# GpSimd makes the last quarter of each expert input weight's low part in a four-layer transformer kernel

**Trace summary.** How to read it: one execution, slowest core, us unless ns; L and a number is a source line. 1 busy time by engine, 2 the same in 40 slices (tenths; PEclk the granted TensorE clock), 3 DMA queues, 4 the chain that set the end, 5 groups by cost and what they waited for, 6 DMA issues and landing times.

```text
span 2057.5 us, 33125 instructions
## 1 busy us (share of the span) xinstructions
PE 1603.7 (78%) x10588; PEld 1486.5 (72%) x10588; DVE 1444.0 (70%) x2914; ACT 878.0 (43%) x1701; POOL 505.0 (25%) x596
## 2 busy tenths in 40 slices
PE   3886399998488788885764988984797289999993
PEld 3776398988477777774564988884687189999993
DVE  4875777775787466666347777775875669898985
ACT  2441356664234222222213666651342157666761
POOL 2431134443142100000001333332432113323221
PEclk9996699999699689997756999997898589999997
DMA  2001376764300200000014766653001247666654
GB/s 72 1 0 42 121 232 206 236 207 140 101 0 1 77 21 0 0 0 0 1 41 144 228 213 206 210 186 106 11 0 42 97 167 242 212 222 211 249 193 141
DMA packets 152994, 235.66 MB, mean 115 GB/s; under 512 B 18280, under 2 KB 120828, under 8 KB 152892
## 3 DMA queue, kind: packets, MB, share of 16 engines
q1 hardware_dynamic: 141660, 203.74, 30.3%
q0 software_dynamic: 11232, 30.69, 4.5%
HBM read 210.66 MB, written 23.72 MB: 114 GB/s over the span
## 4 chain that ended last, share of the span: by engine, by line
PE 52%; DVE 22%; issue 13%; POOL 5%; DMA 4%; ACT 3%; SPq 1%; DVEq 0%; POOLq 0%; ACTq 0%
PE psum L1382 10%; PE psum L1384 10%; PE psum L1383 10%; PE psum L1822 3%; PE psum L1823 3%; PE psum L1824 3%; PE psum L901 3%; DVE w_parts L1611 3%; POOL probs L486 3%; DVE h_parts L1643 2%; DVE x L1750 2%; PE psum L562 2%; PE psum L2032 1%; DMA arena<-xn_scratch,ids_now 1%; PE psum L913 1%
## 5 line engine op out<-in xcount | busy, mean ns | idle before, releaser
L1382 PE MATMUL psum<-xT_parts,w_parts 128*128 128x256 f32 x1024 | 310.1, 303 | 70.7 <-DVE xT_parts L1625 50.7
L1383 PE MATMUL psum<-xT_parts,w_parts 128*128 128x256 f32 x1024 | 305.5, 298 | 0.0
L1384 PE MATMUL psum<-xT_parts,w_parts 128*128 128x256 f32 x1024 | 304.9, 298 | 0.0
L1382 PE MATMUL psum<-w_parts,h_parts 128*128 128x256 f32 x936 | 272.5, 291 | 3.3 <-DVE w_parts L1619 3.3
L1382 PEld LDWEIGHTS psum<-xT_parts,w_parts 128*128 128x128 f32 x1024 | 213.5, 209 | 77.2 <-issue 67.3
L1384 PE MATMUL psum<-w_parts,h_parts 128*128 128x256 f32 x936 | 265.3, 283 | 0.0
L1383 PE MATMUL psum<-w_parts,h_parts 128*128 128x256 f32 x936 | 265.2, 283 | 0.0
L1611 DVE TENSOR_TENSOR w_parts<-arena,w_parts 128x512 fp32r<-128x512 f32 x368 | 236.5, 683 | 32.8 <-ACT w_parts L1492 32.7
L1492 ACT CAST w_parts<-arena 128x512 fp32r<-128x512 f32 x368 | 210.4, 625 | 111.0 <-DMA arena<-in_L_ffn_gate_w 38.1
L1503 ACT CAST w_parts<-arena 128x512 fp32r<-128x512 f32 x276 | 163.0, 625 | 148.1 <-PE psum L1384 124.6
L1383 PEld LDWEIGHTS psum<-xT_parts,w_parts 128*128 128x128 f32 x1024 | 213.9, 209 | 0.0
(11 more groups left out here) (343 smaller groups left out, 3552.3 us busy)
## 6 DMA issues: line engine op xcount, KB each, us to landing
arena<-in_L_ffn_w SPq DMA_DIRECT2D x92, 512.0 KB, 4.9
arena<-in_L_ffn_W SPq DMA_DIRECT2D x92, 512.0 KB, 5.3
arena<-in_L_ffn_gate_w SPq DMA_DIRECT2D x46, 512.0 KB, 5.8
arena<-in_L_ffn_up_w SPq DMA_DIRECT2D x46, 512.0 KB, 5.3
arena<-in_L_ffn_down_w SPq DMA_DIRECT2D x46, 512.0 KB, 6.1
y_back<-ys_scratch SPq DMA_DIRECT2D x48, 256.0 KB, 3.7
xn_scratch<-arena SPq DMA_DIRECT2D x3, 2048.0 KB, 7.5
arena<-in_L_ffn_b SPq DMA_DIRECT2D x23, 128.0 KB, 4.3
```

Of the source, the lines that this page charges most:

```text
L1382: t_eng.matmul(o, ah, bh, start=first, stop=False)
L1383: t_eng.matmul(o, ah, bl, start=False, stop=False)
L1384: return t_eng.matmul(o, al, bh, start=False, stop=last)
```

**Old kernel.**

| | before |
|---|---|
| time, median of 3 runs | 2060.03 us (2051.13 to 2064.55) |
| profiled execution: its time / its span | 2059.23 us / 2057.5 us |
| PE busy | 1603.7 us (78%) |
| DVE busy | 1444.0 us (70%) |
| ACT busy | 878.0 us (43%) |
| POOL busy | 505.0 us (25%) |
| chain that ended last | PE 52%, DVE 22%, issue 13%, POOL 5%, DMA 4%, ACT 3% |

**Computes.**

```python
# layer 0: gelu(x @ w1) @ w2          2048 tokens, D = 256, F = 1024, E = 8, top 2
# layer 2: relu(x @ W1 + b1) @ W2 + b2
# layer 3: (silu(x @ gate_w) * (x @ up_w)) @ down_w
xe = x[tok_idx]
h = jax.nn.silu(jnp.einsum('ech,ehi->eci', xe, gate_w)) * jnp.einsum('ech,ehi->eci', xe, up_w)
ye = jnp.einsum('eci,eih->ech', h, down_w) * top_g[..., None]
out = jnp.zeros_like(x).at[tok_idx.reshape(-1)].add(ye.reshape(-1, H))
```

**Patch.** The fourth quarter of each input weight's low part is made by GpSimd, which does it for the tile two ahead, after its gather for the tile three ahead and before its store for the present tile. VectorE makes the other three. The semaphore of the low parts is divided in two, one for each half of the weight: half 0 counts one increment a tile, half 1 two (one of VectorE, one of GpSimd). TensorE waits for both halves, and SyncE's load of a half for that half.

```diff
-            s_split = [signal(f"moe_w_split{m}", 2 * NT, first=2) for m in range(n_in)]
+            s_split = [[signal(f"moe_w_split{m}_half{h}", (1 + h) * NT, first=1 + h) for h in range(2)] for m in range(n_in)]
...
-                        sp.wait_ge(*s_split[m](none_if_first(2 * s.t - 1 + h)))
+                        sp.wait_ge(*s_split[m][h](none_if_first((1 + h) * s.t)))
...
+                def low_last(s):
+                    part = slice(3 * 512, 4 * 512)
+                    for m in range(n_in):
+                        g.wait_ge(*s_hi[m](4 * s.t + 4))
+                        hi, lo = (z.rearrange("p c f -> p (c f)")[:, part] for z in in_parts[m][s.u])
+                        g.tensor_tensor(lo, raw[m][:, part], hi.bitcast(FP32), ALU.subtract).then_inc(s_split[m][1].sem, 1)
+
                 for k in range(3):
                     gather(Step(0, k))
+                for k in range(2):
+                    low_last(Step(0, k))
 
                 def step(s):
                     if s.at(3).exists():
                         gather(s.at(3))
+                    if s.at(2).exists():
+                        low_last(s.at(2))
                     g.wait_ge(*s_stored[s.u](16 * s.moved))
                     g.wait_ge(*s_y[s.u](s.it + 1))
...
                     for m in range(n_in):
-                        t_eng.wait_ge(*s_split[m](2 * s.t + 2))
+                        for h in range(2):
+                            t_eng.wait_ge(*s_split[m][h]((1 + h) * (s.t + 1)))
...
                 def low(m, s, q):
+                    if q == 3:
+                        return
                     v.wait_ge(*s_hi[m](4 * s.t + q + 1))
                     part = slice(q * 512, (q + 1) * 512)
                     hi, lo = (z.rearrange("p c f -> p (c f)")[:, part] for z in in_parts[m][s.u])
                     ins = v.tensor_tensor(lo, raw[m][:, part], hi.bitcast(FP32), ALU.subtract)
-                    if q % 2 == 1:
-                        ins.then_inc(s_split[m].sem, 1)
+                    if q >= 1:
+                        ins.then_inc(s_split[m][q // 2].sem, 1)
```

**Predicted.** TensorE was taken as the bound for most of the routed stages, VectorE entering between its matmuls. Waits of 20 + 20 + 13 us, less 10 for VectorE, plus 5 for the clock gave 48 us: 2108 us, between 2070 and 2142.

**Outcome.** The edit cost 6.5% of the run time.

| | before | after |
|---|---|---|
| median of 4 runs | 2062.29 us | 2198.34 us (2186.7 to 2203.96) |
| ratio, 95% interval | | 1.0648 (1.0609 to 1.0686) |
| span of the profiled execution | 2057.5 us | 2197.0 us |
| first to last matmul of the hidden product, layer 0 / 2 / 3 | 257.9 / 277.8 / 369.2 us | 301.1 / 337.1 / 400.4 us |

The kernel became 136 us slower, about 6.5%, not 48 us. The stretch of the hidden product is 43 us longer in layer 0, 59 us in layer 2 and 31 us in layer 3, together 134 us of the 139.5 us between the two spans: nearly the whole loss is in the three routed stages.

What follows compares the result with a forecast made beforehand.

Steps and rivals of the forecast that it cites:

- the slower clock: Routed expert stages: matmuls after each TensorE stall run at a lower granted clock, adding about 5 us.
- late steps: Next full tile behind a half tile, seven per routed layer: TensorE waits for GpSimd; 20, 20 and 13 us.
- all other steps, with VectorE's relief: Routed stages: steps without a late low part cost nothing, and VectorE's lighter work gives back 10 us.
- The gain of VectorE's relief: Routed stages: 92 subtractions, 63 us, leave VectorE; at most about 15 us come back, 10 us counted.
- its strongest rival: Late steps absorbed where VectorE bounds, relief counting nearly in full: about 2038 us; 0.07 for faster by over 1%.
- GpSimd's subtraction, estimated at 0.95 us: GpSimd's new low part of 512 columns: half of the 1904 ns for 1024 columns, plus 0.2 us for semaphores.
- The two other kinds of step: Routed steps besides the late one: GpSimd's last subtraction lands about when VectorE's old chain did, so no added wait.

**Why the prediction was wrong in size.**

The direction and the first mechanism held: TensorE waits for GpSimd's low part, which stands behind a store and a gather. The size did not: 48 us forecast, 136 us measured, outside the range. Two steps failed most. One took all steps but the late ones as covered, so that only VectorE's relief counted there, 10 us to the good, and they cost 24 us. The other priced the slower clock at 5 us, and it was about 33 us.

The main cause of the measured outcome is that TensorE now waits for a low part that comes late from GpSimd: its matmuls wait 117.1 us for it, 34 times, where they had no such wait, and then run at the lower clock. The second cause is that GpSimd's subtraction and VectorE's operations shut each other out of SBUF. A kernel in which GpSimd's low part comes as late, but by a fill that reads nothing and a subtraction of 16 columns, parts the two: it took 2158.15 us, 107 us more than the kernel with VectorE's relief alone, and the changed kernel takes 40 us more than that. What shows that the exclusion costs time even where nobody waits for GpSimd is the kernel before with such a subtraction added on GpSimd: it took 2133.98 us, 74 us more. A ladder of kernels, each against the kernel before, takes the loss apart:

| kernel | median | ratio |
|---|---|---|
| VectorE's fourth subtraction cut to 16 columns, nothing on GpSimd | 2051.53 us | 0.9963 |
| on GpSimd, 16 columns, all waits as changed | 2099.07 us | 1.0213 |
| the same with a write-only fill ahead of it, 1.26 us together | 2158.15 us | 1.0491 |
| the changed kernel, 512 columns, 1.28 us | 2198.34 us | 1.0648 |

By the medians (2058.5 to 2062.29 us for the kernel before) the relief of VectorE gives 8.6 us, GpSimd's place in the order takes 48 us, the operation's length 59 us and its reading 40 us; by the ratios the last three are 2.5, 2.8 and 1.6 hundredths of the time before.

In the terms of the prediction's sum, read from TensorE's idle time ahead of hidden matmuls and from its slow matmuls:

| term | forecast | measured |
|---|---|---|
| late steps, at the full tile behind a half tile | 53 us | 70 us |
| all other steps, with VectorE's relief | -10 us | +24 us |
| matmuls at the lower clock | 5 us | 33 us |
| sum | 48 us | 127 of 136 us |

Step by step:

- **The gain of VectorE's relief, at most 15 us.** Right: with the work cut and nothing given to GpSimd the kernel took 2051.53 us, 8.6 us less than before. That the 63 us of busy time counted little fits all 368 of those subtractions making 3% of the chain that ended last. The time of 2038 us that the prediction gave its strongest rival lies 22 us under the time before, more than this bound of 15 us allows.
- **GpSimd's subtraction, estimated at 0.95 us as half of one of 1024 columns.** Too low: its median was 1.28 us. The operation of 1024 columns, a product of attention probabilities, has as its second input one value for each 64 columns, and the weights' subtraction two whole tensors; that this is the reason was not tried. The Trainium skill, page "GPSIMD Engine Reference", section "Engine selection", calls two-input elementwise work about 2x slower on GpSimd than on VectorE; here it is 1.28 against 0.68 us, 1.9 times, so the trace agrees. In the prediction's sum it would add 0.3 us to a late step, and 0.7 us in layer 3, which has two subtractions.
- **One late step in each three, about 53 us of waiting.** The mechanism was right and the size too small: 70 us. In layer 0 the wait was 2.5 to 2.6 us for the 2.8 forecast, in layer 2 3.6 to 3.8 us for 2.8, and in layer 3 3.5 us for 1.8, once 5.1 us. In layer 3 the prediction had the start of the next tile's hidden product wrong. It counted back twelve matmuls from ScalarE's first result and came to 1889.8 us, but the matmuls themselves start at 1888.18 us (the row stands below this list). From there to the two subtractions' end, forecast at 1891.6 us, it is 3.4 us.
- **The two other kinds of step are covered.** This step failed, as it left out the engines' effect on each other. TensorE's idle time ahead of hidden matmuls grew by 94 us, from 70.7 to 165.0 us; without the 70 us of late steps that is 24 us more in the others, where 10 us less was forecast. In layer 0 TensorE's wait for VectorE at the second full tile behind a half one grew from 2.5 to between 2.7 and 3.6 us although VectorE had less to do; in that layer 12 of its subtractions took up to 2.5 us, not 0.68, beside GpSimd's. VectorE's busy time did not fall by 63 us but rose by 8 us. In layer 2 TensorE waited for GpSimd at most of these tiles, 3.3 to 8.3 us, where it had waited 3.3 to 3.5 us before. There the exclusion went mostly the other way round: only 2 of VectorE's subtractions were stretched, but three times GpSimd's copy of two integers was held for 5.6 us by a run of VectorE's operations, and waits of 7.5 to 8.3 us followed. That VectorE holds such a copy is not new with the change: with VectorE's relief alone three of them took 4.13 us, and nothing waited for GpSimd's low part.
- **A slower clock after each stall, 5 us.** Far too small. Of the 128 x 256 matmuls in the three stages, 366 took 0.40 us or more before, and 723 after; at the lower clock they start 0.213 us apart in place of 0.12. The difference of 357 matmuls times 0.093 us is 33 us, an estimate. With the 94 us of idle time it makes 127 of the 136 us.

TensorE's first matmul of the hidden product in that layer 3 step, in the trace of the kernel before:

```profile
1888.18 0.28 PE L1382 MATMUL psum<-xT_parts,w_parts 128*128 128x256 f32 x1
```

That the exclusion is about who reads was tested by changing GpSimd's operation alone. In the kernel before, a subtraction on GpSimd of 1.3 us, waited for by nobody, made 2133.98 us, and a fill of 1.28 us at the same place 2085.65 us; VectorE's subtractions for the input weights took 802 ns on average beside the first and 683 beside the second. Its cast was held up by both (1.94 us and 1.31 us in place of 0.42). The Trainium skill, page "SBUF — State Buffer", section "Who interferes with whom", says that a VectorE instruction with two SBUF inputs contends with a GpSimd instruction that reads SBUF and not with one that only writes it: the trace agrees, 802 against 683 ns. Its section "SBUF: two separate sides" says that the blocked one waits until the other's instruction ends. The trace differs for GpSimd: its copy waited not for one but through ten VectorE instructions in a row.

Moving the low part ahead of the gather does not mend it: with that alone the kernel took 2126.09 us. The waits on GpSimd's subtraction fell to 28.4 us, but TensorE's waits for gathered rows rose from 38.9 us in the kernel before to 63.6 us, those for VectorE's work on the gathered rows from 51.1 to 69.8 us, and the exclusion stayed: VectorE's subtractions for the hidden rows took 794 ns on average.

The 59 us of the length are for the most part lateness: between the two kernels with 16 columns, without and with the fill, VectorE's busy time differs by 3 us (1398.5 and 1401.3 us), and TensorE's waits for GpSimd's low part grow from 70.0 to 118.0 us. What stays open is how the 40 us of the reading divide between VectorE operations that end later and GpSimd copies that are held: the changed kernel has three copies of 5.6 us and the kernel with the fill none, but no run separates the two. The 74 us of the subtraction with nobody waiting do not add to the ladder either, as four subtractions are left to VectorE there; a fill at that place cost 27 us.

**What to carry to other kernels.**

Work moved from VectorE to GpSimd is not taken off VectorE where both read SBUF: here 63 us of subtractions moved and VectorE's busy time rose by 8 us. Before such a move, read in the timeline what GpSimd does between the new operation's inputs and the moment its result is waited for, and whether VectorE casts or reads two SBUF tensors in that time; a step that VectorE bounds pays for each meeting, even if nobody waits for GpSimd. Read from TensorE's own rows when it starts on the tile, not from the engine that waits for its result: here the two lay 1.6 us apart. And price a stall of TensorE with the matmuls behind it: 94 us of added idle time brought about 33 us at the lower clock.

**What was not expected of the hardware.**

- The exclusion depends on what GpSimd does: beside a fill of 1.28 us VectorE's two-tensor subtraction keeps its 0.68 us, beside one subtraction it takes up to 2.5 us, and beside two in a row up to 3.39 us. A cast within SBUF on VectorE is held by either.
- VectorE can hold GpSimd as well, and for longer than one instruction: 5.6 us, three times, for a copy that took 1.2 us at most in the kernel before, until VectorE came to an operation with an input from PSUM.
